# Preparing latents for attention: project before the per-sample mix, with weights laid out ahead

## Chip, cores, metric

One core of a Trainium2 chip runs the kernel. The metric is device time in microseconds (us) of one execution; several runs are taken and their median is used. TensorE is called PE, VectorE DVE, ScalarE ACT, GpSimd POOL; SP is the SyncE queue that issues most transfers.

## The reference, cut to what matters

Shapes: x is 128 samples of 32 tokens by 512. Each sample picks one of 16 32x32 matrices, which mixes its 32 tokens. The mixed rows are projected to 192 query latents, 64 key latents and 64 rotary key features; the first two groups are normalised.

```python
y   = einsum('bct,bcd->bdt', x, weights[condition])     # 32x32 mix of each sample's tokens
q_c = rmsnorm(y @ w_qa, g_qa)                            # 192
kv  = y @ w_kva;  k_c = rmsnorm(kv[..., :64], g_kva);  k_rope = rope(kv[..., 64:])
q   = q_c @ w_qb;  k_nope, v = split(k_c @ w_kvb)        # 32 heads
out = softmax(q k^T / sqrt(192)) v @ w_o
x   = x + out;  x = x + ffn(lora_linear(x))              # not touched by the change
```

## The kernel before

There are two blocks with a barrier of all engines between them: `prepare`, which the change rewrites, and `attend_and_feed`. `prepare` makes, for all 4096 tokens, z (320 columns: 192 query, 64 key latents, 64 rotated key features) and its turned copy, and stores both to scratch memory in HBM. Beside it, it folds the head weights: per head, `w_qb`'s part times `w_kvb`'s key part (into `w0_hi`, `w0_lo`, `w1`), and `w_kvb`'s value part times `w_o` (into `n_hi`, `n_lo`). Products that need full precision are split in a high and a low part of a fast format, made by a copy on ACT (high) and a subtraction on DVE (low).

It runs 16 steps; step i takes one pair of 128-token tiles and folds two heads. Four steps are written out, the rest is a loop of four steps a round. In each step:

- SP loads the pair of x (512 KB, rows of 2 KB), every second step the raw weights of four heads (`q0`, `q1`, `kv` in five transfers, then `wo`), and stores z of the pair two back (`s_kc`, twice `s_q_t`, `s_k_t`).
- POOL builds `mix`, a 128x128 matrix per tile with four 32x32 blocks on its diagonal, by eight copies.
- PE multiplies x by `mix` (L269), which gives the mixed x already turned; folds two heads of the step before (L319, L320, L324); turns the previous pair's z (L292); turns two heads' weights (L306 to L308), each ahead of one of the two projections (L281 to L283, three products for each of four row blocks).
- ACT splits the mixed x, scales z by the inverse norm, copies turned weights and turned z, splits the folded results, squares for the norms.
- DVE makes the low parts, scales `q1` and `kv` by the gains, rotates the key features, inverts the norms.

z and its turned copy `zt` have one buffer each; x, the weights and `mix` two. Semaphores set the order, each engine works its list in order, and SP's list is one queue.

Of the kernel before, what the change touches and what calls it, by code (L numbers as in the profile page):

```python
# [15 lines left out]
F32 = mybir.dt.float32  # L16
# [7 lines left out]
P = 128  # L24
# [31 lines left out]
def prepare(nc, t, w, scratch):  # L56

    FJ = [(0, P), (P, QR1), (QR, P)]
    NS = NT // 2
    STEPS = 4
    QC, KC = 4 * QK, 4 * (ND + VD)
    FOLD = NH * RD
    with ExitStack() as ctx:  # L69
# [4 lines left out]

        q0 = [sb(f"q0{i}", [P, QC]) for i in range(2)]
        q1 = [sb(f"q1{i}", [P, QC]) for i in range(2)]
        kv = [sb(f"kv{i}", [P, 2, ND + VD]) for i in range(2)]
        wo = [sb(f"wo{i}", [P, 4, D]) for i in range(2)]
        head_t = [sb(f"head_t{i}", [P, 384]) for i in range(2)]
        hi_tmp = sb("hi_tmp", [P, 2, 256], F32R)  # L80
        gains = sb("gains", [P, 3])
        gscale = sb("gscale", [P, 2])

        wa_raw = sb("wa_raw", [P, KB, QA])
        wa_hi = sb("wa_hi", [P, KB, QA], F32R)
        wa_lo = sb("wa_lo", [P, KB, QA], F32R)
        cond = sb("cond", [1, B], I32)
        cond_w = sb("cond_w", [P, 16, S])
        rope_tab = sb("rope_tab", [P, 2, RD])
        x_in = [sb(f"x_in{i}", [P, 2, D]) for i in range(2)]  # L90
        mix = [sb(f"mix{i}", [P, 2, P]) for i in range(2)]
        y_hi1, y_lo1 = sb("y_hi1", [P, KB, P], F32R), sb("y_lo1", [P, KB, P], F32R)
        y_of = lambda half: w["q_split"][:, 2 * half:2 * half + 2, :].rearrange("p a (b n) -> p (a b) n", n=P)
        y_hi, y_lo = [y_of(0), y_hi1], [y_of(1), y_lo1]
        z = sb("z", [P, 2, QA])
# [6 lines left out]
        zt = sb("zt", [P, 3, 2, P])  # L102
        turn_ps = [ps(f"turn_ps{i}", [P, KB, P]) for i in range(2)]
        a_ps = [ps(f"a_ps{i}", [P, D]) for i in range(2)]
# [5 lines left out]
        wa_in = sem("wa_in")  # L110
        tab_in = sem("tab_in")
        gains_in = sem("gains_in")
        group_in = [sem(f"group_in{i}") for i in range(2)]
        wo_in = [sem(f"wo_in{i}") for i in range(2)]
        gs_done = sem("gs_done")
        q0_scaled = sem("q0_scaled")
        qkv_scaled = sem("qkv_scaled")
        rope_hi = sem("rope_hi")
        rope_done = sem("rope_done")
        turned = sem("turned")  # L120
        turn_copied = sem("turn_copied")
# [10 lines left out]
        mixed = sem("mixed")  # L132
        y_hi_done = sem("y_hi_done")
        y_lo_done = sem("y_lo_done")
        projected = sem("projected")
        squares_done = sem("squares_done")
# [4 lines left out]
        qk_scaled = sem("qk_scaled")  # L141
        kr_rotated = sem("kr_rotated")
# [4 lines left out]
        x_rows = t["x"].rearrange("b s n -> (b s) n")  # L147
        w_qb, w_kvb, w_o = t["L0_attn_w_qb"], t["L0_attn_w_kvb"], t["L0_attn_w_o"]
        g_qa = t["L0_attn_g_qa"].rearrange("(a b) -> a b", b=1)
        g_kva = t["L0_attn_g_kva"].rearrange("(a b) -> a b", b=1)  # L150

        def run(eng, step):

            for j in range(STEPS):
                step(0, j)
            with eng.Fori(1, NS // STEPS) as n:
                for j in range(STEPS):
                    step(n, j)

        def heads_of(n, j):  # L160

            return 2 * n + (j - 1) // 2, (j - 1) // 2 % 2, 2 * ((j - 1) % 2)

        @block.sync
        def _(sp):
            def group(g, gp):
                wait_for(sp, turned, 4 * (g - 1))
                wait_for(sp, rope_done, g - 1)
                sp.dma_start(q0[gp][:, :], w_qb[0:P, bass.ds(g * QC, QC)]).then_inc(group_in[gp], 16)
                for half in range(2):  # L170
                    sp.dma_start(q1[gp][64 * half:64 * half + 64, :], w_qb[P:QR, bass.ds(g * QC, QC)])\
                        .then_inc(group_in[gp], 16)
                heads = w_kvb[:, bass.ds(g * KC, KC)].rearrange("r (pr hd c) -> hd r pr c", pr=2, hd=2)
                for hd in range(2):
                    sp.dma_start(kv[gp][KVR * hd:KVR * (hd + 1), :, :], heads[hd]).then_inc(group_in[gp], 16)

            def output_rows(g, gp):
                wait_for(sp, folded, 2 * (g - 1))
                sp.dma_start(wo[gp][:, :, :], w_o[bass.ds(g * 4 * VD, 4 * VD), :].rearrange("(h v) n -> v h n", v=VD))\
                    .then_inc(wo_in[gp], 16)  # L180

            def load_x(n, j):
                i = STEPS * n + j
                wait_for(sp, mixed, 2 * (i - 1))
                sp.dma_start(x_in[j % 2][:, :, :], x_rows[bass.ds(i * 2 * P, 2 * P), :].rearrange("(n p) d -> p n d", p=P))\
                    .then_inc(x_loaded[j % 2], 16)

            def store(i):

                cols = bass.ds(i * 2 * P, 2 * P)  # L190
                sp.wait_ge(zt_copied, i + 1)
                pair = lambda a: a.rearrange("p t n -> p (t n)")
                sp.dma_start(scratch["kc"][cols, :].rearrange("(t p) r -> p t r", p=P), z[:, :, QR:QR + KVR])\
                    .then_inc(z_stored, 16)
                sp.dma_start(scratch["q_t0"][:, cols], pair(zt[:, 0, :, :])).then_inc(z_stored, 16)
                sp.dma_start(scratch["q_t1"][:, cols], pair(zt[0:QR1, 1, :, :])).then_inc(z_stored, 16)
                sp.dma_start(scratch["k_t"][:, cols], pair(zt[:, 2, :, :])).then_inc(z_stored, 16)

            def step(n, j):
                load_x(n, j)  # L200
                if j % 2 == 0:
                    group(2 * n + j // 2, j // 2)
                if not isinstance(n, int) or j >= 2:
                    store(STEPS * n + j - 2)
                if j % 2 == 0:
                    output_rows(2 * n + j // 2, j // 2)

            sp.dma_start(cond[:, :], t["itok_B_0_15"].rearrange("(a b) -> a b", a=1)).then_inc(const_in, 16)
            for b in range(BT):
                sp.dma_start(cond_w[b * S:(b + 1) * S, :, :], t["L0_cond_weights"].rearrange("s c d -> c s d"))\  # L210
                    .then_inc(const_in, 16)
            load_x(0, 0)
            sp.dma_start(wa_raw[:, :, 0:QR], t["L0_attn_w_qa"].rearrange("(k p) n -> p k n", p=P)).then_inc(wa_in, 16)
            sp.dma_start(wa_raw[:, :, QR:QA], t["L0_attn_w_kva"].rearrange("(k p) n -> p k n", p=P)).then_inc(wa_in, 16)
            sp.dma_start(ident[:, :], t["identity"]).then_inc(tab_in, 16)
            sp.dma_start(rope_tab[:, :, :], t["rope_tokens"]).then_inc(tab_in, 16)
            sp.dma_start(gains[:, 0:1], g_qa[0:P, :]).then_inc(gains_in, 16)
            sp.dma_start(gains[0:64, 1:2], g_qa[P:QR, :]).then_inc(gains_in, 16)
            sp.dma_start(gains[64:128, 1:2], g_qa[P:QR, :]).then_inc(gains_in, 16)
            for half in range(2):  # L220
                sp.dma_start(gains[64 * half:64 * half + 64, 2:3], g_kva).then_inc(gains_in, 16)
            group(0, 0)
            output_rows(0, 0)
            for j in range(1, STEPS):
                step(0, j)
            with sp.Fori(1, NS // STEPS) as n:
                for j in range(STEPS):
                    step(n, j)
            sp.wait_ge(z_stored, 64 * (NS - 2))
# [9 lines left out]
            store(NS - 2)  # L239
            store(NS - 1)  # L240

        @block.gpsimd
        def _(pool):
# [3 lines left out]
            pool.wait_ge(const_in, 80)  # L247
# [15 lines left out]
        def _(pe):  # L263
            def mix_tile(i, j, tl):

                pe.wait_ge(mix_built, 2 * i + tl + 1)
                wait_for(pe, turn_copied, 2 * (i - 2) + tl + 1)
                for k in range(KB):
                    mm = pe.matmul(turn_ps[tl][:, k, :], x_in[j % 2][:, tl, k * P:(k + 1) * P], mix[j % 2][:, tl, :],  # L269
                                   start=True, stop=True)  # L270
                mm.then_inc(mixed, 1)

            def project(i, tl):
                m = 2 * i + tl
                pe.wait_ge(y_lo_done, m + 1)
                pe.wait_ge(y_hi_done, m + 1)
                if tl == 0:
                    wait_for(pe, qk_scaled, i)
                    wait_for(pe, kr_rotated, i)
                for k in range(KB):  # L280
                    pe.matmul(a_ps[tl][:, 0:QA], y_hi[tl][:, k, :], wa_hi[:, k, :], start=(k == 0), stop=False)  # L281
                    pe.matmul(a_ps[tl][:, 0:QA], y_hi[tl][:, k, :], wa_lo[:, k, :], start=False, stop=False)
                    mm = pe.matmul(a_ps[tl][:, 0:QA], y_lo[tl][:, k, :], wa_hi[:, k, :], start=False, stop=(k == KB - 1))  # L283
                mm.then_inc(projected, 1)

            def turn_tokens(i):

                pe.wait_ge(qk_scaled, i + 1)
                pe.wait_ge(kr_rotated, i + 1)
# [1392 lines left out]
```

## Time and profile before

| | |
|---|---|
| median of 3 runs | 1134.96 us (1134.03 to 1136.49) |
| profiled execution: its time, its span | 1135.3 us, 1133.2 us |
| mean granted PE clock | 0.988 of full speed |
| PE busy | 96% of the span |
| preparation: first matmul to first attention matmul | 8.40 to 162.68 us |

The span runs from the first to the last instruction. Busy is the time in which an engine has an instruction under way; PE's ends are modelled, so a busy PE need not be at its peak. The clock is the share of full speed granted to PE. A line such as L269 is a line of the kernel before. In rows, `[idle before <-releaser]` says how long the engine had been idle and what released it.

### The profile page before, as it was taken

Reading aid. Unit: us, or ns where it says so; the run is one execution under the profiler, and the core shown is the slowest. Engines: PE = TensorE matmul, PEld = TensorE weight load, DVE = VectorE, ACT = ScalarE, POOL = GpSimd, SP = SyncE. Lnnn points to the kernel's source line nnn. Section 1 sums busy time; section 2 is a strip of 40 time slices with the busy share of each in tenths; the row PEclk is TensorE's granted clock in tenths of the full one; section 3 lists DMA queues with packets and bytes.
Section 4 is the critical chain, followed back from the end, with each engine's and each line's share of the span. In section 5 each row is a group of like instructions: output and inputs, shape, how many; then the busy total and the mean of one; then the engine's idle time right before and its main releaser. Section 6 shows DMA issues by size and latency. Waiting matters only on the chain.

```text
span 1133.2 us, 24909 instructions
## 1 busy us (share of the span) xinstructions
PE 1085.6 (96%) x8096; PEld 902.0 (80%) x8096; DVE 689.6 (61%) x1119; ACT 456.1 (40%) x902; POOL 271.3 (24%) x414
## 2 busy tenths in 40 slices
PE   5999986899999999999999999999999998999998
PEld 5888876687788888788888888887888776777877
DVE  2455544666667666676765767656676675455554
ACT  4888763333333333233333333333333334233442
POOL 2212102422222222223322222322222323122220
PEclk9999988899999999999999999999999999999999
DMA  7777722223232232321323122232322326256654
GB/s 205 222 212 236 229 69 64 78 63 92 54 95 83 54 99 65 95 79 53 95 63 100 53 85 83 65 99 54 95 83 54 100 50 193 114 153 176 189 171 144
DMA packets 91340, 123.70 MB, mean 109 GB/s; under 512 B 26907, under 2 KB 44962, under 8 KB 91174
## 3 DMA queue, kind: packets, MB, share of 16 engines
q1 hardware_dynamic: 81766, 105.66, 32.5%
q10 hardware_dynamic: 9536, 17.57, 5.0%
q8 instruction: 20, 0.33, 0.1%
q14 instruction: 18, 0.15, 0.0%
HBM read 64.44 MB, written 25.17 MB: 79 GB/s over the span
## 4 chain that ended last, share of the span: by engine, by line
PE 74%; SPq 4%; DVE 2%; DMA 2%; issue 2%; POOL 1%; ACT 1%; DVEq 0%; POOLq 0%; ACTq 0%
PE o_ps L1198 11%; PE o_ps L1200 10%; PE o_ps L1199 10%; PE s_ps L1166 5%; PE bank L1146 5%; PE bank L1148 5%; PE bank L1147 5%; PE bank L1149 5%; PE bank L1150 5%; PE bank L1183 3%; PE s_ps L684 3%; SPq L1030 2%; PE s_ps L685 2%; PE s_ps L686 2%; PE bank L659 1%
## 5 line engine op out<-in xcount | busy, mean ns | idle before, releaser
L1401 POOL TENSOR_TENSOR rot<-rot_a,rot_b 128x512 f32<-128x512 f32 x128 | 193.1, 1519 | 581.8 <-DVE rot_b L1458 581.8
L1198 PE MATMUL o_ps<-n_hi,c_hi 128*128 128x512 f32 x512 | 210.2, 411 | 4.0 <-DVE c_lo L1498 4.0
L1200 PE MATMUL o_ps<-n_hi,c_lo 128*128 128x512 f32 x512 | 203.4, 397 | 0.0
L1199 PE MATMUL o_ps<-n_lo,c_hi 128*128 128x512 f32 x512 | 203.1, 397 | 0.0
L1498 DVE TENSOR_TENSOR c_lo<-bank,c_hi 128x1024 fp32r<-128x1024 f32 x64 | 78.3, 1224 | 151.3 <-ACT c_hi L1345 151.3
L1146 PE MATMUL bank<-q_split,w_hi 128*128 128x256 f32 x512 | 146.4, 286 | 3.0 <-PEq L69 3.0
L1148 PE MATMUL bank<-q_split,w_hi 128*128 128x256 f32 x512 | 146.1, 285 | 0.0
L1147 PE MATMUL bank<-q_split,w_lo 128*128 128x256 f32 x512 | 146.1, 285 | 0.0
L1149 PE MATMUL bank<-q_split,w 128*128 128x256 f32 x512 | 145.9, 285 | 0.0
L1150 PE MATMUL bank<-q_split,w 128*128 128x256 f32 x512 | 145.8, 285 | 0.0
L1198 PEld LDWEIGHTS o_ps<-n_hi,c_hi 128*128 128x128 f32 x512 | 96.9, 189 | 49.1 <-issue 30.6
L1349 ACT ACTIVATE soft<-soft 128x1024 f32<-128x1024 f32 x32 | 33.9, 1060 | 243.0 <-DVE soft L1474 243.0
L1330 ACT ACTIVATE heads<-bank 64x512 f32<-64x512 f32 x128 | 75.7, 592 | 136.1 <-PE bank L1150 136.1
L1345 ACT ACTIVATE c_hi<-bank 128x1024 fp32r<-128x1024 f32 x64 | 65.6, 1025 | 138.6 <-PE bank L1183 76.7
L1200 PEld LDWEIGHTS o_ps<-n_hi,c_lo 128*128 128x128 f32 x512 | 96.9, 189 | 22.9
L1199 PEld LDWEIGHTS o_ps<-n_lo,c_hi 128*128 128x128 f32 x512 | 97.0, 190 | 19.0
L1146 PEld LDWEIGHTS bank<-q_split,w_hi 128*128 128x128 f32 x512 | 99.2, 194 | 6.1 <-issue 4.6
L1147 PEld LDWEIGHTS bank<-q_split,w_lo 128*128 128x128 f32 x512 | 99.3, 194 | 1.5
L1148 PEld LDWEIGHTS bank<-q_split,w_hi 128*128 128x128 f32 x512 | 99.4, 194 | 0.0
L1149 PEld LDWEIGHTS bank<-q_split,w 128*128 128x128 f32 x512 | 99.4, 194 | 0.0
L1150 PEld LDWEIGHTS bank<-q_split,w 128*128 128x128 f32 x512 | 99.3, 194 | 0.0
L1458 DVE TENSOR_TENSOR rot_a<-bank,tab 128x512 f32<-128x512 f32 x128 | 85.1, 665 | 22.1 <-PE bank L1150 22.0
(168 smaller groups left out, 1889.6 us busy)
## 6 DMA issues: line engine op xcount, KB each, us to landing
heads<-rot SPq DMA_DIRECT2D x512, 64.0 KB, 2.0
x_in<-in_x SPq DMA_DIRECT2D x16, 512.0 KB, 6.1
wo<-in_L_attn_w_o SPq DMA_DIRECT2D x8, 1024.0 KB, 5.5
x_res<-in_x SPq DMA_DIRECT2D x16, 512.0 KB, 4.2
s_x<-x_out SPq DMA_DIRECT2D x16, 512.0 KB, 3.2
out<-heads ACTq DMA_DIRECT2D x32, 256.0 KB, 3.4
rot<-s_x ACTq DMA_DIRECT2D x28, 256.0 KB, 3.2
n_lo<-s_lora_bf SPq DMA_DIRECT2D x100, 64.0 KB, 2.8
```

What stands on the lines that cost most here:

```text
L1146: pe.matmul(out, w["w0_hi"][:, cols], q_split[:, 0, :], start=True, stop=False)
L1147: pe.matmul(out, w["w0_lo"][:, cols], q_split[:, 0, :], start=False, stop=False)
L1148: pe.matmul(out, w["w0_hi"][:, cols], q_split[:, 1, :], start=False, stop=False)
L1149: pe.matmul(out, w["w1"][:, cols], q_split[:, 2, :], start=False, stop=False)
L1150: mm = pe.matmul(out, w["w1"][:, cols], q_split[:, 3, :], start=False, stop=True)
L1198: pe.matmul(o_ps[:, tl, :], c_hi[:, j, toks], w["n_hi"][:, n, :], start=(n == 0), stop=False)
L1199: pe.matmul(o_ps[:, tl, :], c_hi[:, j, toks], w["n_lo"][:, n, :], start=False, stop=False)
L1200: mm = pe.matmul(o_ps[:, tl, :], c_lo[:, j, toks], w["n_hi"][:, n, :], start=False, stop=(n == 15))
L1330: nc.scalar.activation(heads[0:64, 0:4:2, g, :], source[0:64, :, :], ACT.Copy)
L1401: nc.gpsimd.tensor_tensor(rot[:, :, g, :], rot_a[g % 2][:, :, :], rot_b[g % 2][:, :, :], ALU.add).then_inc(rope_added, 1)
L1458: ins = nc.vector.tensor_tensor(dst[:, :, :].rearrange("p x (b s) -> p x b s", s=S), src.unsqueeze(1).to_broadcast(both), tab[:, m, :, :]. ...
L1498: nc.vector.tensor_tensor(view(c_lo), weighed[:, :, tl, :, :], view(c_hi).bitcast(F32), ALU.subtract).then_inc(c_lo_done, 1)
```

## The change

PE now projects the raw x and mixes afterwards: the mix acts on rows, the projection on columns, so they may be exchanged. x comes from the host already turned (`x_cols`), and is split in high and low parts straight from memory. The projected rows are copied to `z_raw`, and one product with `mix` per tile writes the mixed z over the projected rows. The head weights come in the layout that the fold needs (`up_rows`: queries, rotary part, keys, values of four heads, 8 KB a partition; `wo_rows` 8 KB a partition), so the turning of heads is gone; the gains are not multiplied into weights but into z, in one fused DVE op (`scale`) that takes the place of four ACT ops. x is fetched two steps ahead, z and `zt` have two buffers, and the stores have a semaphore for each. The projection weights are loaded on ACT's queue. The last four steps are written out as well.

```diff
             def group(g, gp):
-                wait_for(sp, turned, 4 * (g - 1))
+                wait_for(sp, folded, 2 * (g - 1))
                 wait_for(sp, rope_done, g - 1)
...
+                sp.dma_start(up[gp][:, :].unsqueeze(1), t["up_rows"][:, bass.ds(g, 1), :]).then_inc(up_in[gp], 16)
+                sp.dma_start(wo[gp][:, :, :].rearrange("p h n -> p (h n)").unsqueeze(1), t["wo_rows"][:, bass.ds(g, 1), :])\
                     .then_inc(wo_in[gp], 16)
...
             def step(n, j):
-                load_x(n, j)
-                if j % 2 == 0:
-                    group(2 * n + j // 2, j // 2)
...
+                if not (isinstance(n, int) and i >= NS - 2):
+                    load_x(i + 2, j % 2)
+                if not isinstance(n, int) or i >= 2:
+                    store(i - 2, j % 2)
+                if j % 2 == 0 and not (isinstance(n, int) and i >= NS - 2):
+                    group(2 * n + j // 2 + 1, (j // 2 + 1) % 2)
...
         def _(pe):
...
                 pe.wait_ge(mix_built, 2 * i + tl + 1)
...
+                pe.wait_ge(z_copied, i + 1)
+                pe.matmul(a_ps[j % 2][:, tl, 0:QA], mix[j % 2][:, tl, :], z_raw[:, tl, :], start=True, stop=True)\
+                    .then_inc(mixed, 1)
...
             def step(n, j):
...
+                project(i, j, 0)
+                project(i, j, 1)
+                if later:
+                    fold(n, j)
                 mix_tile(i, j, 0)
                 mix_tile(i, j, 1)
...
+                    turn_tokens(i - 1, (j - 1) % 2)
...
         def _(act):
...
+            def copy_raw(i, j):
+                act.wait_ge(projected, 2 * i + 2)
+                wait_for(act, mixed, 2 * i)
+                nc.scalar.activation(z_raw[:, :, :], a_ps[j % 2][:, :, 0:QA], ACT.Copy).then_inc(z_copied, 1)
...
+                if at(1):
+                    norms(i - 1, (j - 1) % 2)
+                if at(2):
+                    copy_turned(i - 2, j % 2, 2 * n + j // 2 - 1)
+                if not (isinstance(n, int) and i == NS - 1):
+                    split_y(n + (j + 1) // STEPS, (j + 1) % STEPS)
+                if j % 2 == 1:
+                    rope_high(2 * n + j // 2, j // 2, n)
+                copy_raw(i, j)
+                if at(1):
+                    split_out(i - 1)
+                if at(2) and j % 2 == 0:
+                    split_fold(2 * n + j // 2 - 1)
...
         def _(dve):
...
+            def scale(i, parity, stores):
+
+                wait_for(dve, z_turned, i - 1)
+                wait_for(dve, z_stored[parity], 64 * stores)
+                dve.wait_ge(inv_done, i + 1)
+                for tl in range(2):
+                    for k, (c, m) in enumerate([(0, QR), (QR, KVR)]):
+                        nc.vector.scalar_tensor_tensor(z[parity][:, tl, c:c + m], a_ps[parity][:, tl, c:c + m], inv[:, tl, k:k + 1],
+                                                       gain[:, c:c + m], ALU.mult, ALU.mult)
...
+                if at(3) and j % 2 == 1:
+                    fold_lo(2 * n + (j - 3) // 2)
+                if at(1):
+                    key_parts(i - 1, (j - 1) % 2)
+                    invert(i - 1)
+                    scale(i - 1, (j - 1) % 2, 2 * n + (j - 1) // 2)
+                if not (isinstance(n, int) and i == NS - 1):
+                    split_y(n + (j + 1) // STEPS, (j + 1) % STEPS)
+                if at(2) and j % 2 == 0:
+                    rope_lo(2 * n + j // 2 - 1, (j // 2 - 1) % 2)
+                if at(1):
+                    out_low(i - 1)
...
+    arrays["x_cols"] = np.ascontiguousarray(arrays["x"].reshape(NT // 2, 2 * P, KB, P).transpose(3, 0, 2, 1)).reshape(P, NT // 2, -1)
...
```

In `x_cols` a partition's share of one pair is 4 KB of its 64 KB; in `up_rows` and `wo_rows` a group's share is 8 KB of 64 KB.

## Rows read from the trace of the kernel before

**Rows 1.** The page's busy shares, then its forty slices for PE.

```profile
PE 1085.6 (96%) x8096; PEld 902.0 (80%) x8096; DVE 689.6 (61%) x1119; ACT 456.1 (40%) x902; POOL 271.3 (24%) x414
...
PE   5999986899999999999999999999999998999998
```

**Rows 2.** Table by stretches; columns: length, busy us by engine, PEclk, DMA share, GB/s.

```profile
58.80:127.20 68.40, 66.74 (x491) 59.19 (x488) 36.75 (x127) 55.98 (x190) 14.29 (x64) 1.00 0.72 222
160.00:170.00 10.00, 7.32 (x38) 7.35 (x39) 3.56 (x7) 2.47 (x6) 1.27 (x1) 0.66 0.13 39
```

**Rows 3.** Timeline of PE, one step; columns: start, us, instruction, count, [idle before].

```profile
100.59 1.95 PE L269 MATMUL turn_ps<-mix,x_in 128*128 128x128 f32 x16
102.37 0.34 PE L319 MATMUL fold_ps<-head_t 128*128 128x64 f32 x2
...
104.31 0.87 PE L292 MATMUL z_ps<-ident_p,z 128*128 128x128 f32 x6
105.03 0.27 PE L306 MATMUL turn_ps<-ident_p,q 128*128 128x128 f32 x1
...
105.79 0.31 PE L281 MATMUL a_ps<-wa_hi,q_split 128*128 128x320 f32 x1
...
106.23 0.31 PE L281 MATMUL a_ps<-wa_hi,q_split 128*128 128x320 f32 x1
...
109.21 1.95 PE L269 MATMUL turn_ps<-mix,x_in 128*128 128x128 f32 x16
...
113.41 0.87 PE L292 MATMUL z_ps<-ident_p,z 128*128 128x128 f32 x6 [0.41 <-ACT z L434]
```

**Rows 4.** Timeline of PE, first mixing passes of steps 1 and 15.

```profile
21.14 2.88 PE L269 MATMUL turn_ps<-mix,x_in 128*128 128x128 f32 x16 [2.84 <-issue]
...
144.69 1.95 PE L269 MATMUL turn_ps<-mix,x_in 128*128 128x128 f32 x16
```

**Rows 5.** Groups by line, whole run; columns: busy us, mean ns | idle before.

```profile
L1349 ACT ACTIVATE soft<-soft 128x1024 f32<-128x1024 f32 x32 | 33.9, 1060 | 243.0 <-DVE soft L1474 243.0
...
L433 ACT ACTIVATE z<-a_ps,inv 128x192 f32<-128x192 f32 x32 | 13.5, 421 | 2.6 <-DMA s_k_t<-zt 1.0 <-DVE inv L549 0.6
...
L414 ACT ACTIVATE zt<-z_ps 128x512 f32<-128x512 f32 x16 | 9.5, 595 | 0.0
...
L1474 DVE TENSOR_TENSOR soft<-soft,mx 128x1024 f32<-128x1024 f32 x32 | 39.2, 1225 | 1.1
...
L257 POOL COPY mix<-cond_w 32x32 f32 x128 | 29.5, 230 | 104.5 <-issue 64.0 <-PE turn_ps L269 40.4
```

**Rows 6.** Table by stretches, as rows 2, where the transfer engines are full.

```profile
68.00:72.00 4.00, 4.00 (x30) 3.28 (x26) 1.77 (x4) 2.99 (x8) 1.30 (x5) 1.00 0.98 347
105.00:107.00 2.00, 2.00 (x17) 2.00 (x16) 0.61 (x2) 1.45 (x4) 0.69 (x3) 1.00 0.98 373
114.00:116.00 2.00, 2.00 (x17) 1.95 (x16) 0.58 (x1) 1.32 (x4) 0.61 (x3) 1.00 1.05 247
```

**Rows 7.** Transfers by tile: queue, count, KB each, median us from issue to landing.

```profile
wo<-in_L_attn_w_o SPq DMA_DIRECT2D x8, 1024.0 KB, 5.5
...
s_k_t<-zt SPq DMA_DIRECT2D x16, 128.0 KB, 1.9
```

**Rows 8.** Timeline of the start: SP's queue, PE.

```profile
3.20 0.49 SPq L185 DMA_DIRECT2D x_in<-in_x  x1
...
13.92 0.61 PE L281 MATMUL a_ps<-wa_hi,q_split 128*128 128x320 f32 x1
```

**Rows 9.** Timeline of the end of the preparation: SP's queue, DVE, PE.

```profile
159.23 0.38 SPq L193 DMA_DIRECT2D s_kc<-z  x1
...
160.71 0.58 SPq L197 DMA_DIRECT2D s_k_t<-zt  x1
...
161.76 0.43 DVE L489 TENSOR_TENSOR w<-fold_ps,hi_tmp 64x256 fp32r<-64x256 f32 x1
...
162.68 0.55 PE L1146 MATMUL bank<-q_split,w_hi 128*128 128x256 f32 x1 [2.95 <-PEq L69]
```

More of the change, by code:

```diff
@@ L155, in run, with group_of @@
                 step(0, j)
-            with eng.Fori(1, NS // STEPS) as n:
+            with eng.Fori(1, NS // STEPS - 1) as n:
                 for j in range(STEPS):
                     step(n, j)
-        def heads_of(n, j):
+            for j in range(STEPS):
+                step(NS // STEPS - 1, j)
+        def group_of(n, j):
             return 2 * n + (j - 1) // 2, (j - 1) // 2 % 2, 2 * ((j - 1) % 2)
@@ L190, in store @@
+            def store(i, parity):
                 cols = bass.ds(i * 2 * P, 2 * P)
+                rows, turned = z[parity], zt[parity]
                 sp.wait_ge(zt_copied, i + 1)
                 pair = lambda a: a.rearrange("p t n -> p (t n)")
-                sp.dma_start(scratch["kc"][cols, :].rearrange("(t p) r -> p t r", p=P), z[:, :, QR:QR + KVR])\
-                    .then_inc(z_stored, 16)
-                sp.dma_start(scratch["q_t0"][:, cols], pair(zt[:, 0, :, :])).then_inc(z_stored, 16)
@@ L222, in _ @@
-            group(0, 0)
[L223 to L229, printed above, removed]
+                sp.dma_start(scratch["kc"][cols, :].rearrange("(t p) r -> p t r", p=P), rows[:, :, QR:QR + KVR])\
+                    .then_inc(z_stored[parity], 16)
+                sp.dma_start(scratch["q_t0"][:, cols], pair(turned[:, 0, :, :])).then_inc(z_stored[parity], 16)
@@ L230, in _ @@
+            run(sp, step)
+            for parity in range(2):
+                sp.wait_ge(z_stored[parity], 64 * (NS // 2 - 1))
             first = slice(0, CT)
@@ L263, in _, with project @@
         def _(pe):
+            def project(i, j, tl):
+                if tl == 0:
+                    pe.wait_ge(y_hi_done, i + 1)
+                    pe.wait_ge(y_lo_done, i + 1)
+                    wait_for(pe, z_done, i - 1)
+                rows = slice(tl * P, (tl + 1) * P)
+                out, hi, lo = a_ps[j % 2][:, tl, 0:QA], y_hi[j % 2], y_lo[j % 2]
+                for k in range(KB):
+                    if isinstance(i, int) and i == 0 and tl == 0:
+                        pe.wait_ge(wa_hi_done, k + 1)
+                        pe.wait_ge(wa_lo_done, k + 1)
+                    pe.matmul(out, hi[:, k, rows], wa_hi[:, k, :], start=(k == 0), stop=False)
+                    pe.matmul(out, hi[:, k, rows], wa_lo[:, k, :], start=False, stop=False)
+                    mm = pe.matmul(out, lo[:, k, rows], wa_hi[:, k, :], start=False, stop=(k == KB - 1))
+                mm.then_inc(projected, 1)
@@ L264, in mix_tile @@
             def mix_tile(i, j, tl):
                 pe.wait_ge(mix_built, 2 * i + tl + 1)
[L267 to L284, printed above, removed]
@@ L310, in fold @@
             def fold(n, j):
-                i = STEPS * n + j
-                g, gp, h0 = heads_of(n, j)
+                g, gp, h0 = group_of(n, j)
+                pair = STEPS * n + j - 1
                 if h0 == 0:
                     wait_for(pe, nope_done, g)
+                    pe.wait_ge(up_in[gp], 16 * (n + (j - 1) // 4 + 1))
+                for h in (h0, h0 + 1):
+                    keys_t = up[gp][:, KEY + h * KVR:KEY + (h + 1) * KVR]
+                    pe.matmul(fold_ps[:, 0, h, :], up[gp][:, h * QN:h * QN + P], keys_t, start=True, stop=True)
+                    pe.matmul(fold_ps[:, 1, h, :], up[gp][:, h * QN + P:(h + 1) * QN], keys_t, start=True, stop=True)
@@ L328, in step @@
                 i = STEPS * n + j
-                first = isinstance(n, int) and j == 0
+                later = not (isinstance(n, int) and i == 0)
                 pe.wait_ge(x_loaded[j % 2], 16 * (2 * n + j // 2 + 1))
+                project(i, j, 0)
+                project(i, j, 1)
+                if later:
+                    fold(n, j)
                 mix_tile(i, j, 0)
                 mix_tile(i, j, 1)
-                if not isinstance(n, int) or j >= 2:
-                    fold(n if j else n - 1, (j - 1) % STEPS)
@@ L335, in step @@
-                if first:
-                    pe.wait_ge(wa_hi_done, 1)
-                    pe.wait_ge(wa_lo_done, 1)
-                    project(i, 0)
-                    project(i, 1)
-                    pe.wait_ge(tab_in, 32)
-                else:
-                    turn_tokens(i - 1)
-                    turn_head(n, j, 0)
-                    project(i, 0)
-                    turn_head(n, j, 1)
-                    project(i, 1)
+                if later:
+                    if isinstance(n, int) and i == 1:
+                        pe.wait_ge(ident_in, 16)
+                    turn_tokens(i - 1, (j - 1) % 2)
@@ L348, in _ @@
             run(pe, step)
[L349 to L352 removed]
             fold(NS // STEPS, 0)
+            turn_tokens(NS - 1, 1)
         @block.scalar
         def _(act):
[L357 to L369 removed]
@@ L386, in split_y @@
-            def split_y(i, tl):
-                m = 2 * i + tl
-                act.wait_ge(mixed, m + 1)
-                wait_for(act, projected, m - 1)
-                nc.scalar.activation(y_hi[tl][:, :, :], turn_ps[tl][:, :, :], ACT.Copy).then_inc(y_hi_done, 1)
-            def copy_head(i, hd):
-                act.wait_ge(turned, 2 * (i - 1) + hd + 1)
-                wait_for(act, folded, i - 1)
-                src = turn_ps[hd][:, :, :].rearrange("p a b -> p (a b)")[:, 0:384]
-                nc.scalar.activation(head_t[hd][:, :], src, ACT.Copy).then_inc(turn_copied, 1)
+            act.dma_start(wa_raw[:, :, :], t["wa_rows"]).then_inc(wa_in, 16)
@@ L417, in norms @@
-            def norms(i, tl):
-                act.wait_ge(projected, 2 * i + tl + 1)
-                for k, (c, m) in enumerate([(0, QR), (QR, KVR)]):
-                    nc.scalar.activation(wa_raw[:, tl, c:c + m], a_ps[tl][:, c:c + m], ACT.Square,
-                                         accum_out=sumsq[:, tl, k:k + 1]).then_inc(squares_done, 1)
-            def roots(i):
+                wait_for(act, z_stored[parity], 64 * stores)
+                nc.scalar.activation(zt[parity][:, :, :, :], z_ps[:, :, 0:3, :].rearrange("p t j n -> p j t n"), ACT.Copy)\
+                    .then_inc(zt_copied, 1)
@@ L425, in roots, with norms @@
+            def norms(i, parity):
+                for tl in range(2):
+                    act.wait_ge(mixed, 2 * i + tl + 1)
+                    for k, (c, m) in enumerate([(0, QR), (QR, KVR)]):
+                        nc.scalar.activation(squares[tl][:, c:c + m], a_ps[parity][:, tl, c:c + m], ACT.Square,
+                                             accum_out=sumsq[:, tl, k:k + 1]).then_inc(squares_done, 1)
                 act.wait_ge(squares_done, 4 * i + 4)
+                wait_for(act, norm_done, i)
@@ new lines, in step @@
+                if not (isinstance(n, int) and i == NS - 1):
[3 more added lines that the diff above has]
+                copy_raw(i, j)
+                if at(1):
+                    split_out(i - 1)
+                if at(2) and j % 2 == 0:
+                    split_fold(2 * n + j // 2 - 1)
+            split_y(0, 0)
+            act.wait_ge(wa_in, 16)
+            for k in range(KB):
+                nc.scalar.activation(wa_hi[:, k, :], wa_raw[:, k, :], ACT.Copy).then_inc(wa_hi_done, 1)
@@ L506, in rope_lo @@
-                for x in range(2):
-                    cols = bass.ds(g * 256 + x * P, P)
-                    last = lo(w["w1"][64:128, cols].rearrange("r (h f) -> r h f", h=4),
-                              qv[64:128, :, ND + x * HR:ND + (x + 1) * HR],
-                              hi_tmp[64:128, 0, x * P:(x + 1) * P].rearrange("r (h f) -> r h f", h=4))
-                last.then_inc(rope_done, 1)
+                cols = bass.ds(g * 256, 256)
+                lo(w["w0_lo"][:, cols], up[gp][:, ROPE:ROPE + 256], w["w0_hi"][:, cols])
@@ L572, in _ @@
+                if at(1):
+                    out_low(i - 1)
+            split_y(0, 0)
+            for k in range(KB):
+                dve.wait_ge(wa_hi_done, k + 1)
+                lo(wa_lo[:, k, :], wa_raw[:, k, :], wa_hi[:, k, :]).then_inc(wa_lo_done, 1)
+            dve.wait_ge(gain_in, 16)
+            nc.vector.tensor_scalar(gain[:, 0:QR], gain[:, 0:QR], QK ** -0.5, None, ALU.mult).then_inc(gain_done, 1)
+            dve.wait_ge(gain_done, 1)
+            dve.wait_ge(tab_in, 16)
             run(dve, step)
-            out_low(NS - 2)
+            rope_lo(NH // 4 - 1, (NH // 4 - 1) % 2)
@@ L574, in _ @@
+            key_parts(NS - 1, 1)
+            invert(NS - 1)
+            scale(NS - 1, 1, NS // 2 - 1)
             for j in range(2):
```

328 lines of the change are left out of this document (106 added, 222 removed).

## The prediction

> **What bounds the kernel now.** I read the page's busy shares and its forty slices first [rows 1]. TensorE (PE) is busy in 96% of the span and nearly everywhere at nine tenths; the two soft places are the start and the slices around 160 us, where the preparation ends and the attention begins. The change is in the preparation alone, so the next view is a table by stretches [rows 2]. In the middle of the preparation PE is busy for 66.74 of 68.40 us at full clock, ScalarE (ACT) for 55.98 and VectorE (DVE) for 36.75, while the transfer engines have a share of 0.72: PE sets the pace, with ACT and the transfers not far behind. The stretch from 160 us shows a granted clock of 0.66, for a reason seen below.
>
> PE's timeline then gives one step (one pair of 128-token tiles) [rows 3]. Step 10 runs from 100.59 to 109.21, 8.62 us with no idle time. Its parts: mixing x, 1.78 (100.59 to 102.37, 16 passes of 128 columns, so 0.111 each); folding two heads and their output rows, 1.94 (to 104.31); turning z, 0.72 with the hand-over; turning one head's weights, 0.32 (105.03 to 105.79 holds it and three matmuls, and three matmuls take 0.44 by the next pair of starts), and this twice; projecting, 24 matmuls at 0.147, 3.52. The following step waits 0.41 for ACT's scaled z in front of the turn (the row at 113.41), and steps alternate so. Between the first pass of step 1 and that of step 15 lie 144.69 - 21.14 = 123.55 us [rows 4], 8.83 a step.
>
> **The change, part by part.** I compare from the start of step 1 to the first matmul of the attention (162.68), and take everything behind that as unchanged: the attention's code is, and its first store chain starts some 9 us later, long after the last z has landed.
>
> PE: projecting first makes the mix act on 320 columns of z instead of 512 of x, in two matmuls of two passes each. At 0.111 per 128 columns a pass is 0.278, and four are 1.11, so 0.67 is saved. The head turns go: 0.65. The odd step's wait for z goes, since z is made a step later than it is mixed and is turned behind the next mix. Loop over PE: 8.62 - 0.67 - 0.65 = 7.30 us.
>
> ACT, DVE and GpSimd (POOL): ACT was busy for 55.98 / 68.40 of 8.83 [rows 2], that is 7.2 a step. It gains the copy of raw z (640 columns, about 0.70, between the 0.60 for 512 and the 1.06 for 1024) and loses the four scalings of z, the two longer of which alone are 2 x 0.42 [rows 5], and besides those the head copies and a scaling of q. So it stays under 7.2 with nothing else counted. Splitting x becomes one op of 1024 in place of two of 512. DVE, 36.75 / 68.40 of 8.83 or 4.7, takes the scaling over (1.75 at most, below) and stays under 6.5. POOL still builds the mix with eight copies, 230 ns each and 500 of issue between them, 5.8 us a step [rows 5], under 7.30. None binds by its sum. Between the end of a projection and its mix ACT needs 0.2 + 0.70, which the fold's 1.94 covers; if the fold were not there, each step would be 0.9 longer, as step 0 is.
>
> The transfers are where the second loop lies. Every two steps the SyncE (SP) queue moves the weights of four heads (up 1.05 MB, wo 1.05 MB) and two x pairs (0.52 MB each), with eight stores of z. All go through one queue in order: wo alone takes 5.5 us from issue to landing [rows 7], 3.0 of it transfer at 350 GB/s. The next group is issued only when `rope_done` says that DVE's `rope_lo` is through, which stands behind `split_y`, which stands behind `scale` on DVE; and `scale(i-1)` now waits until the stores of pair i-3 have landed, which are queued behind the last group and the x behind it. Hence a loop of two steps: group and one x, 2.62 MB / r; issue, start and landing around it, 2.2 (2.5 by wo's row, 1.5 by the store's 1.9 less 0.4 of transfer); four stores, 1.3; scale 1.3, split 1.22, rope_lo 0.85 (two of 0.43, as the piece of 256 columns in [rows 9]), hand-overs 0.6; scale is bounded below and split is the op of 1024 columns in [rows 5]. That is 2.62 / r + 7.5. The rate r with full engines was 347 GB/s over 4 us and 373 over 2 us, with rows of 2 KB; the slowest full stretch, with 1 KB pieces of kv, was 247 [rows 6]. The new pieces are 4 and 8 KB, so I take 360, between the two upper rows: 7.28 + 7.5 = 14.78, or **7.39 a step**, a little more than PE's 7.30. At 373 PE decides (7.30), at 347 it is 7.53.
>
> DVE's new fused scaling has no row: two pieces of 192 columns and two of 64, with the gain as second tensor. If it cost what ACT's scalings cost it would be 1.5 with the key's addition on top, 1.75; if the pieces overlap as short DVE ops do, 0.85. I take 1.3 in all; the ends are 0.45 per two steps either way, 3 us in the sum.
>
> A rule speaks against the new layout. Rows of one new transfer lie 64 KB apart (8 x 8 KB or 16 x 4 KB). The Trainium skill ("DMA: Bandwidth & Descriptors", Latency and other measured facts) says that copies of 128 rows whose pitch is a large power of two lose rate: 207 of 214 GB/s at 512 KiB, 164 at 2 MiB, 103 at 4 MiB. By its smallest pitch the loss would be 3%, 0.22 in two steps and some 1.5 us in all; no run shown here has such a pitch.
>
> The start: before, x is issued at 3.20 and PE projects from 13.92, behind the mix of the first tiles [rows 8]. After, x goes first at 0.8 and the projection weights on ACT's queue beside it; 1.18 MB at 360 GB/s and 2.5 around it: both there by 6.6. Split of x on ACT to 7.7, on DVE to 9.1, first weight piece split at 9.6; project from 9.7, half of the 24 matmuls at half clock (twice 0.147) and half at full, to 15.0; copy to 15.9, mix to **17.0**, where step 1 starts, 4.1 earlier than 21.14. The bounds are all of it at half clock (+1.8) and the splits hidden in the loading (-1.5).
>
> The end: let S be the start of step 15, 17.0 + 14 x 7.39 = 120.5. Its mix ends at S + 3.52 + 1.94 + 1.11 = S + 6.6. ACT's list from there is long: norms 1.0, turned copy 0.8, q split 0.7, output rows 0.6, fold 0.7, last turned copy 0.8, and about 0.9 of waiting for q, which is loaded only after its stores have landed: 5.5, estimates scaled from the 0.60 of 512 columns in [rows 5]. Then SP issues four stores, 2.06 (159.23 to 161.29), and the engines meet, 0.5 (162.19 to 162.68) [rows 9]. So S + 14.7 = 135.2, where before 144.69 led to 162.68. SP's stores are the last to arrive there; before it was DVE's fold. PE is idle for some 3 us ahead of the attention, before and after (2.95 in the last row), so I leave the clock of 0.66 behind it as it is; if it came back at once, 3 us would go.
>
> **Sum.** 162.68 - 135.2 = 27.5. From the profiled execution's 1135.3 (span 1133.2) that gives 1107.8; the runs' median is 0.3 lower, so **1107.5 us**. The unknowns above (rate +1.9 and -1.3, scaling 3, start 1.8, end 1.5) make 1103 to 1112 if the mechanism holds.
>
> **Rivals.**
> Case 1, as above, with the loop of transfers and PE within 0.2 of each other. 0.70.
>
> Case 2, the transfers bind clearly. The share is 0.72 already, and the loop has nothing to spare. At 300 GB/s it is (8.73 + 7.5) / 2 = 8.12 a step, 14 x 0.73 = 10.2 more: 1117.7; at the slowest row's 247, 9.05 and 1130.7. For it: all is behind one queue, and x is due soon after the group ahead of it. Against: pieces larger than those of the fast rows. 0.16.
>
> Case 3, slower than before. The same loop, with pieces 64 KB apart moving at under 234 GB/s: then a step is 9.36, and the 0.53 lost on each of 14 steps eats the 7.4 won at start and end. At 200 it is 10.3 and 1148.3. No stretch with full engines in rows 6 is so slow, but none has that pitch. The rule of the Trainium skill named above ("DMA: Bandwidth & Descriptors", Latency and other measured facts) would say this only from its larger pitches on. 0.06.
>
> Case 4, better. Large pieces run well above 373, PE's 7.30 rules, and the waits at the end or the half clock behind them vanish: 1100 to 1103. 0.08.
>
> About 0.2% (2.3 us) is what the measurement can tell from no change. Faster 0.93 (cases 1, 2, 4), same 0.02 (where 2 meets 3), slower 0.05. The range, 1101 to 1118, leaves out the far part of 2, case 3 and the best of 4, 0.18 in all.
>
> **What will show it.** PE's steps 7.2 to 7.6 us apart, mixing x replaced by passes of 320 columns at about 0.27; no matmul that turns heads; step 1 at about 17 us; the first attention matmul at 132 to 138. If I am right about the second loop, DVE's first scaling op waits for a store of z in some steps, and the group's issue follows `rope_lo` directly. Wrong, if PE waits for `y_lo` or for copied z in every second step by over a microsecond (case 2), if full-share stretches move under 300 GB/s (2, 3), or if ACT or DVE have no idle time.

## The result, and the profile after

The changed kernel takes **1104.67 us** in the median of four runs (1103.26 to 1104.95), the kernel before 1135.29 beside it: ratio 0.9728, 95% interval 0.9711 to 0.9745. The profiled execution took 1104.54, its span is 1102.8 (before 1133.2), 30.4 less.

The table by stretches answers to [rows 2] and [rows 6]: the start, the middle of the preparation, the first 6 us of the attention (columns as there).

```profile
10.00:20.00 10.00, 9.11 (x46) 8.56 (x45) 2.72 (x9) 4.67 (x13) 3.87 (x15) 1.00 1.01 413
60.00:118.00 58.00, 58.00 (x368) 48.21 (x367) 38.44 (x120) 38.70 (x121) 18.95 (x65) 1.00 0.76 263
134.12:140.12 6.00, 6.00 (x39) 6.00 (x40) 2.10 (x4) 1.18 (x2) 1.29 (x1) 0.75 0.06 20
```

In the middle PE has no idle time at all, and ACT fell to 38.70 of 58. Full transfer engines move 413 GB/s with the new pieces. The last row's 0.75 was 0.50 in the first 6 us of the attention before, where the first scores came 183.66 - 162.68 = 20.98 behind its start:

```profile
162.68:168.68 6.00, 6.00 (x28) 6.00 (x29) 1.29 (x2) 1.18 (x2) 1.27 (x1) 0.50 0.00 0
...
183.66 3.64 PE L1166 MATMUL s_ps<-heads,keys 128*32 128x256 f32 x32 [8.45 <-DMA heads<-rot]
```

PE's timeline, which answers to [rows 3, 4, 8, 9]: the project of steps 0 and 1, one whole step, the project of step 15, the last turn, the attention's first matmul and first scores.

```profile
9.44 0.60 PE L240 MATMUL a_ps<-wa_hi,q_split 128*128 128x320 f32 x1 [9.44 <-DVE wa_lo L386]
...
17.16 0.55 PE L240 MATMUL a_ps<-wa_hi,y_hi 128*128 128x320 f32 x1
...
66.65 1.34 PE L249 MATMUL a_ps<-z_raw,mix 128*128 128x320 f32 x4
67.83 0.82 PE L258 MATMUL z_ps<-ident_p,z 128*128 128x128 f32 x6
68.40 0.39 PE L240 MATMUL a_ps<-wa_hi,q_split 128*128 128x320 f32 x1
...
72.01 0.33 PE L270 MATMUL fold_ps<-up 128*128 128x64 f32 x2
...
73.95 0.54 PE L249 MATMUL a_ps<-z_raw,mix 128*128 128x320 f32 x1
...
119.50 0.39 PE L240 MATMUL a_ps<-wa_hi,y_hi 128*128 128x320 f32 x1
...
129.70 0.87 PE L258 MATMUL z_ps<-ident_p,wa_raw 128*128 128x128 f32 x6 [0.81 <-DVE wa_raw L441]
134.12 0.55 PE L1045 MATMUL bank<-q_split,w_hi 128*128 128x256 f32 x1 [3.54 <-PEq L64]
...
153.74 3.64 PE L1065 MATMUL s_ps<-heads,keys 128*32 128x256 f32 x32 [8.47 <-DMA heads<-rot]
```

A step is 73.95 - 66.65 = 7.30: mixing 1.18, turning 0.57, projecting 3.61, folding 1.94. From step 1 to 15 it is (119.50 - 17.16) / 14 = 7.31. The attention starts 162.68 - 134.12 = 28.56 earlier; the other 1.84 of the 30.4 come behind it.

The second loop shows in the waits of DVE and of SP's queue from 20 to 120 us (total, times, longest):

```profile
DVE wa_raw L438 <- DMA s_k_t<-zt: 6.8, 6, 2.0
...
SPq L53 <- DVE w L386: 11.4, 6, 2.8
```

The second buffer of z lies in `wa_raw`. So in these 100 us six scalings, of odd pairs, wait for a store of z, and six group issues wait for `rope_lo`; PE never notices.

### The profile page after: what moved, and what is told of

It is laid out like the page before. It is cut to its first block, busy times and chain, and to the rows that moved or that the text cites. A ratio compares the mean times of both kernels' runs of the same rounds, so it can differ in the third digit from the quotient of the medians.

```text
span 1102.8 us, 23745 instructions
## 1 busy us (share of the span) xinstructions
PE 1059.2 (96%) x7808; PEld 871.1 (79%) x7808; DVE 691.3 (63%) x1090; ACT 417.5 (38%) x745; POOL 279.6 (25%) x414
## 4 chain that ended last, share of the span: by engine, by line
PE 73%; SPq 6%; DVE 3%; DMA 2%; issue 2%; POOL 2%; ACT 1%; POOLq 0%; DVEq 0%
PE o_ps L1097 11%; PE o_ps L1099 10%; PE o_ps L1098 10%; PE s_ps L1065 5%; PE bank L1045 5%; PE bank L1047 5%; PE bank L1046 5%; PE bank L1049 5%; PE bank L1048 5%; SPq L928 4%; PE s_ps L582 3%; PE bank L1082 3%; PE s_ps L583 2%; PE s_ps L584 2%; POOL rot L1300 2%
```

## Experiments

**Is PE alone the pace?** Each mixing product twice:

```diff
+ pe.matmul(a_ps[j % 2][:, tl, 0:QA], mix[j % 2][:, tl, :], z_raw[:, tl, :], start=True, stop=True)
  pe.matmul(a_ps[j % 2][:, tl, 0:QA], mix[j % 2][:, tl, :], z_raw[:, tl, :], start=True, stop=True)\
```

> Each product that mixes z is issued twice into the same place, so TensorE has 1.18 us more in a step (the four passes of 320 columns in the trace of after) and no other engine has more. Theory A, TensorE alone sets the pace of the preparation and has no slack: a step grows from 7.30 to 8.48, 15 steps give about +17.7, and with the first one's about +19: 1123 to 1124. Theory B, the loop of transfers, scaling and splitting that the prediction put at 14.78 for two steps sets the pace, and TensorE only looks full: less than +5.

Measured 1124.00 (1120.89 to 1125.21), +19.3: theory A. A step became 8.38 (mixing at 65.74, 74.12, 82.49), and DVE's waits for stores were gone. The second passes cost 1.08 a step and not 1.18, so 16 steps give 17.2, and the attention started 16.94 later (151.06); that the median hit 1123 to 1124 is partly luck.

**How far below is the next limit?** One of the three products left out:

```diff
- pe.matmul(out, hi[:, k, rows], wa_lo[:, k, :], start=False, stop=False)
```

> The product of the high part of x with the low part of the projection weights is left out (8 of 24 matmuls of a step, 1.17 us by 0.147 each), so the output is less exact. It asks how far the next limit lies below TensorE's 7.30. Theory A, the second loop is real but faster than predicted: with the 413 GB/s measured in after it is 2.62 MB / 0.413 + 7.5 = 13.85 for two steps, 6.92 a step, so only 0.38 of the 1.17 is won on each of 14 steps, with the start about -7: 1097 to 1099. Theory B, no such loop stands near: a step takes what TensorE needs, 6.13, and about 14 x 1.17 + 1 = 17 go: 1087 to 1089. If the loop of the prediction held at its own 7.39, nothing would be won (1103 to 1105).

Measured 1102.89 (1101.44 to 1104.24): only -1.8. Rows of DVE and of SP's queue:

```profile
37.66 1.13 DVE L437 SCALAR_TENSOR_TENSOR wa_raw<-a_ps,inv,gain 128x192 f32<-128x192 f32 x4 [2.25 <-DMA s_k_t<-zt]
...
53.13 1.13 DVE L437 SCALAR_TENSOR_TENSOR wa_raw<-a_ps,inv,gain 128x192 f32<-128x192 f32 x4 [5.46 <-DMA s_k_t<-zt]
...
67.03 1.13 DVE L437 SCALAR_TENSOR_TENSOR wa_raw<-a_ps,inv,gain 128x192 f32<-128x192 f32 x4 [2.39 <-DMA s_k_t<-zt]
...
69.84 0.42 DVE L385 TENSOR_TENSOR w<-up,w 64x256 f32 x1
...
81.08 1.13 DVE L437 SCALAR_TENSOR_TENSOR wa_raw<-a_ps,inv,gain 128x192 f32<-128x192 f32 x4 [4.19 <-DMA s_k_t<-zt]
...
95.20 1.13 DVE L437 SCALAR_TENSOR_TENSOR wa_raw<-a_ps,inv,gain 128x192 f32<-128x192 f32 x4 [4.24 <-DMA s_k_t<-zt]
...
110.19 1.13 DVE L437 SCALAR_TENSOR_TENSOR wa_raw<-a_ps,inv,gain 128x192 f32<-128x192 f32 x4 [4.96 <-DMA s_k_t<-zt]
```

```profile
56.63 0.35 SPq L152 DMA_DIRECT2D up<-in_up_rows  x1
...
70.48 0.35 SPq L152 DMA_DIRECT2D up<-in_up_rows  x1
```

From group to group it is 13.85 here: group and stores take 10.40 (56.63 to 67.03), the way over DVE to the next issue 3.45. From scaling to scaling the three middle rounds (53.13 to 95.20) take 14.02 on average, or 7.01 a step, where PE needs 6.13. The rounds on either side took 15.47 and 14.99, so that all five average 14.51, or 7.25. So the loop is real, and lies 0.05 to 0.3 a step below PE's 7.30.

The total lies next to the 1103 to 1105 that the expectation gave for a loop of 7.39, but the stretches say otherwise: the attention started at 127.74, 6.38 earlier than after, as theory A said, and 5.9 of that was still there at the group of scores at 876.78 (882.64 in after). The end did not follow. The first 6 us of the attention show a granted clock of 0.62 for 0.75 (first scores 0.65 later against the start), and two stretches of 20 us, from 907.74 and 967.74, show 0.91 where after shows 1.00: by an estimate from these shares 3.6 us of the loss. Why the clock fell so late, and whether the waits in the preparation have to do with it, is open.

**More traffic in the loop:**

```diff
+ sp.dma_start(scratch["up_twin"][:, bass.ds(g, 1), :], t["up_rows"][:, bass.ds(g, 1), :]).then_inc(extra, 16)
+ sp.dma_start(scratch["wo_twin"][:, bass.ds(g, 1), :], t["wo_rows"][:, bass.ds(g, 1), :]).then_inc(extra, 16)
```

> Behind each group of weights the same queue copies the same 2.1 MB once more, to memory that nobody reads; the computation is unchanged. Theory A, the loop as the prediction wrote it: (2.62 + 2.1) MB / 0.413 + 7.5 = 18.9 us for two steps, 9.45 a step, 2.15 more on 14 steps, about +30: 1133 to 1137. Theory B, only the amount counts against the engines' rate, as transfers run ahead of their use: 5.8 MB (weights twice, two x, eight stores) / 0.413 = 14.1 for two steps, 7.05 a step, still under 7.30: 0 to +2 (1104 to 1107).

Measured 1141.89 (1140.97 to 1142.24), +37.2: nearer theory A, but above its range. A round took 20 us by the issues of `wo` at 57.84, 77.36 and 97.77, and 19.5 over five rounds (38.17 to 135.84), for 18.9. Theory B's 14.1 is out. But the amount counts too. The shares of the transfer engines over the five rounds lie between those of these two:

```profile
76.90:97.30 20.40, 16.46 (x96) 13.53 (x95) 9.55 (x31) 10.29 (x34) 4.22 (x16) 0.92 0.81 296
...
116.50:135.50 19.00, 14.72 (x84) 11.66 (x83) 9.52 (x31) 8.73 (x26) 3.80 (x15) 0.92 0.87 318
```

At 0.84 on average the transfers alone fill some 16.4 us of each 19.5 (an estimate from these shares), already more than PE's 14.6. The waits in the row add about 3 us to that.

**One buffer for z and its turned copy:**

```diff
- z = [sb("z", [P, 2, QA]), wa_raw[:, 2:4, :]]
+ z = [sb("z", [P, 2, QA])] * 2
- zt = [sb(f"zt{i}", [P, 3, 2, P]) for i in range(2)]
+ zt = [sb("zt0", [P, 3, 2, P])] * 2
...
- wait_for(dve, z_stored[parity], 64 * stores)
+ wait_for(dve, z_stored[1 - parity], 64 * (stores + parity))
```

> z and its turned copy go back to one buffer each, as before the change; all else as after. Theory A, the two buffers carry the change's pace: the scaling of a pair must wait until the stores of the pair ahead of it have landed, which are queued behind a group of 2.1 MB in every second step; a loop of one step then holds turn, copy, stores (2.1 issue + 1.9 landing), the queue ahead of them (up to 5) and the scaling 1.3: 8 to 22 us more, 1113 to 1127. Theory B, the second buffers are not needed: stores land before the next scaling anyway, less than 2 us (1103 to 1107).

Measured 1155.82 (1154.49 to 1157.13), +51, more than twice theory A's upper end and slower than before. The loop is one of two steps: each scaling waits for the pair just ahead, so it passes the queue twice in a round. Scalings of this kernel:

```profile
44.32 1.13 DVE L438 SCALAR_TENSOR_TENSOR z<-a_ps,inv,gain 128x192 f32<-128x192 f32 x4 [8.20 <-DMA s_k_t<-zt]
52.02 1.12 DVE L438 SCALAR_TENSOR_TENSOR z<-a_ps,inv,gain 128x192 f32<-128x192 f32 x4 [3.82 <-DMA s_k_t<-zt]
67.84 1.13 DVE L438 SCALAR_TENSOR_TENSOR z<-a_ps,inv,gain 128x192 f32<-128x192 f32 x4 [10.15 <-DMA s_k_t<-zt]
```

This round is 67.84 - 44.32 = 23.5 us; the five from 44.32 to 154.79 average 22.1, for 14.6.

**x one step ahead:**

```diff
- load_x(i + 2, j % 2)
+ load_x(i + 1, (j + 1) % 2)
```

> x is fetched one step ahead instead of two; all else as after. Theory A, the two steps are needed: each second x then stands in the queue right behind a group of 2.1 MB and is used next, so group and x (2.62 MB / 0.413 + 2.2 = 8.6 us) and the two splits (1.05 and 1.22) end 10.9 us after the group's issue, and that issue follows the start of TensorE's step by 4.8 us or more (mix norms, scaling, split, low parts). 15.7 for two steps instead of 14.6, on seven pairs of steps +8: 1110 to 1118. Theory B, one step's lead is enough, transfers are hidden anyway: 0 to +2 (1103 to 1107).

Measured 1150.22 (1148.02 to 1151.42), +45.6. The place was right: every second x was issued behind the group, at 54.44. It came 10.9 after the group's issue at 52.19, where the expectation had 8.6 for that and 10.9 with both splits.

```profile
52.19 0.36 SPq L152 DMA_DIRECT2D up<-in_up_rows  x1
...
63.13 1.06 ACT L306 ACTIVATE q_split<-x_in 128x1024 fp32r<-128x1024 f32 x1 [7.89 <-DMA x_in<-in_x_cols]
...
65.54 2.47 PE L248 MATMUL a_ps<-z_raw,mix 128*128 128x320 f32 x4 [6.24 <-ACT z_raw L311]
...
75.66 0.35 SPq L152 DMA_DIRECT2D up<-in_up_rows  x1
```

The price was not: the next group went out at 75.66, 23.5 later (21.9 on average over five rounds, 30.58 to 140.19). The late split holds up ACT's copy of raw z behind it, PE waits 6.24 us for that copy, and mix, turn, project and fold follow before the next group may go. After that wait PE ran slower as well: the mix took 2.26 for 1.18 (its turn began at 67.80). The expectation had taken two splits for this whole chain.

**The weights alone,** against the kernel before; `copy_head` and both `scale_group` go too:

```diff
- sp.dma_start(q0[gp][:, :], w_qb[0:P, bass.ds(g * QC, QC)]).then_inc(group_in[gp], 16)
+ sp.dma_start(up[gp][:, :].unsqueeze(1), t["up_rows"][:, bass.ds(g, 1), :]).then_inc(up_in[gp], 16)
...
- turn_head(n, j, 0)
- turn_head(n, j, 1)
```

> One part alone, from the kernel before: the head weights come already turned and grouped, and the turns, the copies of turned heads and the scaling of weights go; x is still mixed first and projected then, with one buffer for z and fetches as before. The gains of the two norms and the score scale are left out of the result. Theory A, by the prediction's sum: TensorE's step loses the head turns, 8.62 - 0.65 = 7.97 (with the wait for z up to 8.2), on 15 steps -9 to -13: 1122 to 1126. Theory B, with one buffer for z the stores queued behind the large groups hold the scaling back, as they do with one buffer in the kernel after: no gain or a loss, 1133 to 1150.

Measured 1117.49 (1116.15 to 1118.94), ratio 0.9849 (0.9834 to 0.9864): 17 of the 30 us. PE's rows of this kernel, mixing of steps 1, 2 and 15, and the attention's first matmul:

```profile
19.02 1.95 PE L241 MATMUL turn_ps<-mix,x_in 128*128 128x128 f32 x16
27.30 1.95 PE L241 MATMUL turn_ps<-mix,x_in 128*128 128x128 f32 x16
...
131.24 1.95 PE L241 MATMUL turn_ps<-mix,x_in 128*128 128x128 f32 x16
...
147.10 0.55 PE L1039 MATMUL bank<-q_split,w_hi 128*128 128x256 f32 x1 [3.59 <-PEq L70]
```

A step is (131.24 - 27.30) / 13 = 8.00, as theory A had it. The gain came out above theory A's because start (21.14 to 19.02) and end (17.99 to 15.86 behind step 15) gave 2.1 each, which it did not count; in the profiled execution 3.2 more came behind the attention's start. The other 13 us belong to the change's other parts together; no run separates them.

Theory B falls: ACT waited 2.9 us in all for stores. So one buffer for z is enough in this kernel and costs 51 in the one after. Why is not separated: here x is mixed first, but `up` and `wo` are also issued a step apart (`wo` at 60.83, `up` at 68.98, `wo` at 75.57), so that less stands ahead of the stores.

**Does the large pitch cost?** As the kernel with two products, the inputs packed:

```diff
- t["up_rows"][:, bass.ds(g, 1), :]
+ t["up_rows"][bass.ds(g, 1), :, :].rearrange("g p n -> p g n")
```

(`wo_rows` and `x_cols` likewise.)

> As the kernel that leaves out the product of the high part of x with the low part of the projection weights, in which TensorE has room and the loop of transfers sets the pace, and besides the three large inputs lie in memory one group after the other: the rows of one transfer follow each other directly instead of 64 KB apart. Theory A, the distance of 64 KB costs nothing: every second scaling of z is still about 14.0 us behind the one before, as at 67.03 and 81.08 without it, and the time is the same within 1 us. Theory B, the distance takes the 3% of rate that the prediction named as a possible cost: 2.62 MB in 6.15 instead of 6.35 us, 13.8 for two steps, 1.4 us less in all; at 10% it would be 4.

Measured 1102.29 (1100.05 to 1103.64) for 1102.89.

```profile
52.59 1.13 DVE L437 SCALAR_TENSOR_TENSOR wa_raw<-a_ps,inv,gain 128x192 f32<-128x192 f32 x4 [4.58 <-DMA s_k_t<-zt]
...
94.63 1.13 DVE L437 SCALAR_TENSOR_TENSOR wa_raw<-a_ps,inv,gain 128x192 f32<-128x192 f32 x4 [4.12 <-DMA s_k_t<-zt]
```

The three middle rounds take 14.01, for 14.02; all five (37.67 to 109.68) 14.40, for 14.51. So theory B's 0.2 a round is not seen. As single rounds differ by more than that, a cost of up to 0.1 a round stays possible.

**What is left at the two ends?** Products ahead of step 0 and behind the last turn; in a second kernel the last stores split as well:

```diff
+ for _ in range(24):
+     mm = pe.matmul(a_ps[1][:, 0, 0:P], mix[1][:, 0, :], mix[1][:, 1, :], start=True, stop=True)
  run(pe, step)
...
  turn_tokens(NS - 1, 1)
+ for _ in range(12):
+     pe.matmul(a_ps[0][:, 0, 0:P], ident[:, :], ident[:, :], start=True, stop=True)
...
```

> The kernel after with 24 products of zeros on TensorE while it waits for x at the start, and 12 products of the identity behind its last turn, into places that nobody reads; the result is unchanged. Theory A, the granted clock is what is lost at both ends: project and mix of the first step at full clock, step 1 some 2.3 us earlier, and the first 4 us of the attention at 1.00 instead of 0.63, 1.5 us; together -3 to -4: 1100.5 to 1102. Theory B, other engines set both ends (splits of the weights at the start, the rotated heads' chain at the attention): within 1 us of after.

```diff
+ act.dma_start(scratch["q_t1"][:, cols], pair(zt[1][0:QR1, 1, :, :])).then_inc(z_stored[1], 16)
+ act.dma_start(scratch["k_t"][:, cols], pair(zt[1][:, 2, :, :])).then_inc(z_stored[1], 16)
...
```

> As the kernel with the products that keep the clock up (9 at the end), and besides two of the last pair's four stores are issued on ScalarE's queue instead of SyncE's. Theory A, SyncE's four issues, 131.45 to 133.51, are what the engines meet on last, as the prediction said of the end: the attention starts 1.0 us earlier than without the split, 1099.5 to 1101. Theory B, the meeting waits for something else (TensorE, VectorE's last fold at 131.70): no more than 0.3 us from the split.

PE's rows of the first of them:

```profile
15.18 0.55 PE L243 MATMUL a_ps<-wa_hi,y_hi 128*128 128x320 f32 x1
...
132.16 0.36 PE L1054 MATMUL bank<-q_split,w_hi 128*128 128x256 f32 x1 [0.88 <-PEq L64]
...
150.45 3.59 PE L1074 MATMUL s_ps<-heads,keys 128*32 128x256 f32 x32 [8.47 <-DMA heads<-rot]
```

Measured 1103.66 (1102.36 to 1105.90) and 1103.11 (1100.75 to 1105.10): -1.0 and -1.6, no more than the spread and outside theory A's ranges. Yet the parts came much as theory A had them. With the products step 1 started at 15.18, the attention at 132.16 with a granted clock of 1.00 in its first 6 us, the first scores 3.3 earlier (150.45 for 153.74). At the last group of scores 2.2 of these were left (907.7 for 909.9), and 2.2 in the span (1100.6 for 1102.8). Where the other 1.1 went is not settled, and the medians cannot tell 2.2 from 1.0.

With the stores split as well the attention started at 131.59:

```profile
131.59 0.36 PE L1060 MATMUL bank<-q_split,w_hi 128*128 128x256 f32 x1 [0.81 <-PEq L64]
```

That is 0.74 earlier against step 1, which began at 15.35. This kernel also has 9 products at the end instead of 12, but SP's last store is what the start follows: the attention begins 0.61 behind the end of its issue in after (133.51), with the products (131.55) and with the split (130.98) alike.

The first scores wait for copies that put rotated heads in place, sixteen issued one after the other on SP. Four of these were moved to ACT's queue, on top of the kernel just told:

```diff
+ act.dma_start(heads[row:row + HR, h, 2:4, :], rot[HR * h:HR * h + HR, x, 2:4, :]).then_inc(rope_placed, 16)
```

> As the kernel with the products that keep the clock up and the last stores split, and besides four of the first sixteen copies that put the rotated heads in place in the attention are issued on ScalarE's queue, behind its last copy there, instead of SyncE's. The trace of after has TensorE wait 8.47 us for these sixteen (10.11 us of issue on SyncE). Theory A, their issue on one queue sets this wait: four issues of 0.63 less, 2.5 us earlier first scores, 1100 to 1101.5. Theory B, what follows the first scores (the softmax, the next queries) waits for something else: less than 1 us.

Measured **1099.62** (1099.17 to 1102.10), ratio 0.9698 (0.9680 to 0.9715), below every run of the kernel after: the best version here. Without the move the runs reached from 1100.75 to 1105.10, so the two overlap, and the trace has to show the move's share.

```profile
147.62 3.64 PE L1080 MATMUL s_ps<-heads,keys 128*32 128x256 f32 x32 [6.54 <-DMA heads<-rot]
```

First scores at 147.62 for 150.05 without the move, and PE's wait 6.54 for 8.64: theory A. Of the 2.4, 0.3 came ahead of the attention, which started at 131.26.

## Why the prediction was right, and where it missed

The forecast of 1107.5 was 2.8 above the measurement, which lies inside the range. It named the right two limits, but not the one that decides; as it put them only 0.09 a step apart, the total could not show the mistake. By its own steps:

- **PE's step, 7.30.** Measured 7.30, but the parts differ: mixing 1.18 for 1.11, projecting 3.61 for 3.52, turning 0.57 for 0.72. The sum came out by cancelling.
- **The second loop, 7.39 a step, "a little more than PE's 7.30".** This is the step that failed, by size: the loop exists, as the kernels with two products and with more traffic show, but takes 7.01 in its middle rounds and 7.25 over all five. In the round shown, group, x and stores took 10.40 for 10.78, the way over DVE 3.45 for 3.97, of which scaling with the key's addition 1.24 for 1.3, the split 1.13 for 1.22, the hand-overs 0.2 for 0.6. The assumed 360 GB/s is below the 413 of a full stretch at the start; but with 413 the group's part would be 9.84, so how its 10.40 divides into rate and waiting is open. In after PE decides, in that as in case 4; 14 steps at 0.08 less are 1.1.
- **The fold covers ACT's copy of z.** Right: PE waits for z only in step 0, 0.89, as was said. ACT and DVE stayed far below their bounds, at 4.9 a step each (38.70 and 38.44 of 58, by 7.30).
- **The start, 17.0.** Measured 17.16: project from 9.44 for 9.7, but 17 of the 24 matmuls at half clock instead of twelve, at 0.267 each and not twice 0.147.
- **The end, S + 14.7.** Measured 14.62. That SP's last stores are met last is shown: the start follows their issue by 0.61 in three kernels, and splitting them moved the attention by 0.74.
- **"Everything behind that as unchanged."** It missed by 1.84: the first scores came 19.62 behind the attention's start for 20.98 before, as the clock came back sooner (0.75 for 0.50 over 6 us) although PE was idle for 3.54 us, not less than the 2.95 before. The text had named this clock, and left it as it was. The other 0.48 came further on and has no cause shown.
- Together: start +0.2, steps -1.1, end -0.1, behind -1.8: -2.9 against the forecast's sum.
- **Cases 2 and 3.** The transfers do not bind in after (PE has no idle time in the middle; a full stretch moved 413 GB/s), and the packed run shows no loss of that size for the pitch. The Trainium skill ("DMA: Bandwidth & Descriptors", Latency and other measured facts) has 207 of 214 GB/s at its smallest pitch, 512 KiB. The estimate from it, 3% or 1.4 us in that kernel, does not appear in its rounds.

## What to carry to other kernels

Where two limits lie close, make one of them lighter to see the other: the gain that does not come names it. A loop through a queue is priced by following one round through every engine until it closes; both experiments priced by a part of the round came out two to six times dearer. A second buffer or an earlier fetch has to be priced in the order of work and of transfers in which it will stand: one buffer for z cost 2.9 us of waits in one kernel here and 51 us in another.

## What the runs showed of the hardware beyond the expected

- The clock column can miss the start of a run: from 10 to 14 us it shows a granted clock of 1.00 while projecting matmuls are 0.267 apart. With products of zeros ahead of them they are 0.147 apart from the first on, so which of the two levels (1.2 and 2.4 GHz) holds there is read from the spacing.
- How long PE was idle just ahead of the attention does not by itself give the clock behind it: 3.54 us were followed by 0.75 over 6 us after the change, 2.95 by 0.50 before; with products up to 0.88 us before the restart it was 1.00.
- A gain in one stage can be gone by the end: in the kernel with two products 6.4 us were gained up to the attention and 2.2 of the span were left, most of the loss in two stretches at a clock of 0.91 some 800 us later. The packed kernel shows 0.91 there too, in the stretches of 20 us from 900 and 960.
